# The first normalisation of a four-layer transformer: rows turned before they are normalised, mean and power applied behind the turn

## The chip, the cores and the metric

The program runs on all eight cores of one Trainium2 chip. Each core takes four of the 32 sequences and shares nothing with the others, so the cores run the same instructions on other data. The metric is device time in microseconds (us) of the slowest core, as a median over runs. A profile shows one execution; its stretches are counted in us from the first instruction of the core.

## The reference, cut to what matters

The input `x` is 32 sequences of 128 tokens of 128 numbers. Four layers follow one another, each an attention to a context of 77 keys and then a feed-forward block, with a residual sum and a layer norm ahead of each block:

```python
def _layernorm(x, axis=-1, eps=1e-05):
    m = jnp.mean(x, axis=axis, keepdims=True)
    v = jnp.var(x, axis=axis, keepdims=True)
    return (x - m) / jnp.sqrt(v + eps)
...
x = x + _L0_xattn_ref(_layernorm(x, axis=-1), ctx_1024, mask_BxSxS2_if1, L0_xattn_Wq, ...)
x = x + _L0_ffn_ref(_layernorm(x, axis=-1), L0_ffn_W_in, L0_ffn_b_in, L0_ffn_W_out)
...
```

The change touches the very first of these layer norms and what follows it in `_L0_xattn_ref`: the query `q` is a product of the normalised rows with `Wq`, the keys `k` and the values `v` are products of the context `ctx_1024` with `Wk` and `Wv`, there are 16 heads of 8 numbers, and the scores are `q` times `k` per head.

## The kernel before, in words

A core keeps its four sequences on chip throughout (`x_stream`, tokens on the partitions), in two pairs of sequences, pair 0 and pair 1. Each phase of the program is a class with one method for each engine, and the engines run their lists in the order in which the phases stand in `build`; semaphores are the only tie between engines. Nothing is scheduled by a tool: the order on each engine is the order of the code.

What sets the work at the start is the following.

- SyncE issues the loads in one queue: the rows of pair 0, the pack `w_first` (an identity matrix, `w_q`, `w_k`, two biases and a mask that says which rows belong to which head), the turned context `ctxT`, the pack `w_rest` (`w_v`, `w_o`), pair 1, and then the weights of later phases.
- GpSimd (`Start.gpsimd`) clears small constants, then the buffers `head_qT` and `head_powers`, then `x_placed_v` and `x_natural` (`HeadsContext.clear`), and then computes the power: `Chip.power` adds the epsilon to the variance (L255) and raises it to -1/2 (L260, into `ln_rstd`).
- VectorE (`Start.vector`) clears `x_v`, waits for the rows, takes their statistics (`Chip.statistics`, L244 and L249), waits for the power, and normalises the two sequences (`Chip.normalise`, L268, into `xn`). Then `fill_ones` writes seven small pieces of ones into `x_v` (L460).
- TensorE (`Start.tensor`) runs 23 products of zeros (`keep_clock`, L230), whose result nobody reads, and then the head of `HeadsAttention.tensor`: it turns the two normalised sequences (`Chip.turn`, L277), makes the keys from `ctxT` (`make_k`, L466), the query from the turned rows (`project_q`, L670), the values (`make_v`, L492), and then the scores (`scores`, L684).
- ScalarE loads its table, copies the turned rows out of the accumulators (`take_turned`, L284, into `xnT`), takes the keys with their bias (`take_k`, L473, into `x_kT`), and half of the query's pieces (L772); VectorE takes the other half (L782). Behind `take_k`, GpSimd multiplies the keys of a sequence with the mask of heads (`own`, L482, into `x_own_kT`).

The scores of the first half of the heads of sequence 0 wait for three things, which the code says in three lines (L677 to L679):

```python
pe.wait_ge(buf.q_by_act, 2 * nth(self.run, j // PAIR) - 1 + half)
pe.wait_ge(buf.q_by_vector, 2 * nth(self.run, j // PAIR) - 1 + half)
pe.wait_ge(self.context.own_ready, j + 1)
```

For the first scores this is one piece of the query from each of ScalarE and VectorE, and the first multiplied keys from GpSimd. Everything behind goes through these scores: the maxima, the powers, the turned powers, the sums and the next layers.

Of the kernel before, what the change touches and what calls it, by code (L numbers as in the profile page):

```python
# [171 lines left out]
class Chip:  # L172
# [5 lines left out]
    def __init__(self, nc, top, dram):  # L178
        self.nc, self.top, self.dram = nc, top, dram
        sb, sem = self.sb, self.sem  # L180
        self.x = sb("x_stream", [128, SEQS, DIM])
        self.stats = sb("ln_stats", [128, SEQS, 6])
        self.mean_var = sb("ln_mean_var", [128, SEQS, 2])
        self.shifted = sb("ln_shifted_var", [128, SEQS])
        self.rstd = sb("ln_rstd", [128, SEQS])
        self.xn = sb("xn", [128, SEQS, DIM])
        self.xnT = sb("xnT", [128, COLS])
        self.outT = sb("outT", [128, COLS])
        self.idle = sb("idle", [128, 128], BF16)
        self.ident16 = sb("ident16", [128, 128], BF16)  # L190
        self.minus_half = sb("minus_half", [128, SEQS])
        self.rms_eps = sb("rms_eps", [128, SEQS])
        self.ln_eps = sb("ln_eps", [128, SEQS])

        self.wide = [sb("wide0", [128, 8, COLS]), sb("wide1", [128, MOE_CHUNKS + 1, COLS])]
        self.carrier, self.settles = sb("carrier", [128, 8]), 0
        self.act_carrier = sb("act_carrier", [128, 1])
        self.ctxT = sb("ctxT", [128, SEQS, SPAN])
        self.ctx = sb("ctx", [KEYS, SEQS, DIM])
        self.bank = top.enter_context(nc.psum_tensor("bank", [128, 8, 512], F32))  # L200
        self.w = {name: Packed(nc, top, dram, name, BF16 if name == "masks16" else F32)
                  for name in PACKS}
        self.w["x0"] = InTwo(self.w["first"], self.w["rest"])
        self.w["x1"] = InTwo(self.w["x1"], self.w["x1"])
        self.x_in = [sem(f"x_in{g}") for g in PAIRS]
        self.ident = self.w["first"]["ident"]
        self.ident16_ready = sem("ident16_ready")
        self.ctxT_in, self.ctx_in, self.consts_set = sem("ctxT_in"), sem("ctx_in"), sem("consts_set")

        self.updated, self.measured, self.merged, self.var_ready = (  # L210
            sem("updated"), sem("measured"), sem("merged"), sem("var_ready"))
        self.rstd_ready, self.xn_ready, self.turned, self.xnT_ready = (
            sem("rstd_ready"), sem("xn_ready"), sem("turned"), sem("xnT_ready"))
        self.outT_ready, self.out_turned = sem("outT_ready"), sem("out_turned")

    def sb(self, name, shape, dt=F32):
        return self.top.enter_context(self.nc.sbuf_tensor(name, shape, dt))
# [92 lines left out]
class Phase:  # L310


    def sync(self, sp):
        pass
# [14 lines left out]
class Start(Phase):  # L329


    def __init__(self, chip, x0, x1, attention, context):
        self.chip, self.x0, self.x1, self.attention, self.context = chip, x0, x1, attention, context

    def sync(self, sp):
        chip, d = self.chip, self.chip.dram
        sp.dma_start(chip.x[:, seqs(0), :], d["x"][seqs(0), :, :].rearrange("b t d -> t b d"))\
# [19 lines left out]

    def tensor(self, pe):

        pe.wait_ge(self.chip.consts_set, 1)  # L360
        self.chip.keep_clock(pe, 23, TURN[1])

    def scalar(self, act):
        act.wait_ge(self.chip.consts_set, 2)
        self.chip.load_table(ACT.Exp)

    def vector(self, dve):
        self.x0.fill_zeros(self.chip.nc.vector)
        dve.wait_ge(self.chip.x_in[0], 16)
        self.chip.statistics(dve, 0, 0)  # L370
        self.chip.normalise(dve, 0, 0)

    def gpsimd(self, pool):
        chip, nc = self.chip, self.chip.nc
# [2 lines left out]
        nc.gpsimd.memset(chip.rms_eps[:, :], RMS_EPS).then_inc(chip.consts_set, 1)  # L377
        nc.gpsimd.memset(chip.ln_eps[:, :], LN_EPS).then_inc(chip.consts_set, 1)
        self.attention.fill(pool)
        self.x0.clear(nc.gpsimd)  # L380
        pool.wait_ge(chip.consts_set, 4)
        chip.power(pool, 0, 0)


class HeadsContext:
# [242 lines left out]
class HeadsAttention(Phase):  # L628
# [177 lines left out]
    def tensor(self, pe):  # L806
# [57 lines left out]
            last.then_inc(self.buf.heads_summed, 1)  # L864

        if not self.follows:
            self.w.wait(pe)
            chip.turn(pe, self.p, 0, self.turn_bank(0))
            self.context.make_k(pe)
            self.project_q(pe, 0)  # L870
            self.context.make_v(pe)
        pe.wait_ge(buf.filled, 2)
# [46 lines left out]
    def scalar(self, act):  # L919
# [39 lines left out]
                "p (h c) -> p h c", h=HEADS)).then_inc(self.buf.sums_taken, 1)  # L959

        if not self.follows:
            chip.take_turned(act, self.p, 0, self.turn_bank(0))
            self.context.take_k(act)
            act.wait_ge(buf.filled, 1)
            self.take_q_by_act(act, 0)
# [47 lines left out]
    def vector(self, dve):  # L1013
        chip, nc, buf = self.chip, self.chip.nc, self.buf

        if not self.follows:
            self.w.wait(dve)
            dve.wait_ge(buf.filled, 1)
            self.context.fill_ones(nc.vector, dve)
            self.take_q_by_vector(dve, 0)  # L1020
            dve.wait_ge(chip.x_in[1], 16)
            chip.statistics(dve, 0, 1)
# [741 lines left out]
class SlotAttention(Phase):  # L1764
# [13 lines left out]
    def __init__(self, chip, p, context, x3, mix):  # L1778
# [15 lines left out]
        (self.h_ready, self.squared, self.squares_summed, self.energy_ready, self.rms_ready,  # L1794
         self.rms_spread, self.q_made, self.q_taken, self.hidden_made, self.hidden_taken,
         self.scaled, self.scores_ready, self.scores_taken, self.offset_ready, self.powers_ready,
         self.inverted, self.shares_ready, self.updates_made, self.summed, self.mixed_ready,
         self.update_turned, self.update_ready, self.r_made, self.new_made, self.z_made,
         self.r_ready, self.z_ready, self.rest_ready, self.driven, self.drive_ready,
         self.new_ready, self.kept, self.out_turned) = (  # L1800
# [1 line left out]
                "h_ready", "squared", "squares_summed", "energy_ready", "rms_ready", "rms_spread",  # L1802
                "q_made", "q_taken", "hidden_made", "hidden_taken", "scaled", "scores_ready",
                "scores_taken", "offset_ready", "powers_ready", "inverted", "shares_ready",
                "updates_made", "summed", "mixed_ready", "update_turned", "update_ready", "r_made",
# [1123 lines left out]
```

## Time and profile before

| what | us |
|---|---|
| median of 3 runs | 202.82 (202.52 to 203.0) |
| the profiled execution, its own time | 202.51 |
| span of its slowest core, core 0 | 200.7 |
| spans of its other cores | 200.4 to 200.6 |

The profiled execution took 202.51 us, 1.8 us more than the span of its slowest core. It is 0.31 us below the median of the runs. Busy shares of the span on core 0 are 91% for TensorE, 69% for VectorE, 53% for ScalarE and 27% for GpSimd. These are averages over the whole program; the change lies within the first 9 us, where the share of each engine is another, so the start is read from its own stretch: which wait ends last ahead of each step.

### The profile page before, as it was taken

The numbers are of one execution on the slowest core, as the hardware profiler recorded it, in microseconds if no ns is written. First come the engines' busy times: TensorE is split into PE (matmuls) and PEld (weight loads), VectorE is DVE, ScalarE is ACT, GpSimd is POOL, SyncE is SP. The second block draws the span as 40 slices with busy tenths as digits, with TensorE's granted clock in tenths as the row PEclk, the third lists the DMA queues.
The fourth block names the chain that finished last, engine by engine and source line by source line (L and its number), as shares of the span: only waits on it lengthen the run. The fifth ranks groups of instructions, "written<-read, shape, count | busy, mean of one in ns | idle before, by whom it ended". The sixth has DMA issues, their size and how long they took to land.

```text
span 200.7 us, 3504 instructions; the slowest of 8 cores (200.4 to 200.7 us)
## 1 busy us (share of the span) xinstructions
PE 183.5 (91%) x1132; PEld 146.6 (73%) x1132; DVE 138.0 (69%) x473; ACT 107.3 (53%) x288; POOL 53.3 (27%) x105
## 2 busy tenths in 40 slices
PE   8889998999999978999998998999989878998993
PEld 5568897878887857878875878877767665367772
DVE  2596677497678789987497985367666594966723
ACT  2566656835345854655586652747667441542241
POOL 8354361010003022654010011203103018361110
PEclk9999999999999999999999999999999999999998
DMA  5951997000000000000000000000000000000001
GB/s 94 288 179 23 319 306 235 12 0 0 0 3 0 2 2 3 0 0 2 3 0 0 2 3 0 0 0 3 0 0 2 2 3 0 0 0 0 5 0 52
DMA packets 4546, 7.74 MB, mean 39 GB/s; under 512 B 1763, under 2 KB 3555, under 8 KB 4144
## 3 DMA queue, kind: packets, MB, share of 16 engines
q1 hardware_dynamic: 4528, 7.52, 12.6%
q8 instruction: 9, 0.15, 0.3%
q14 instruction: 9, 0.07, 0.1%
HBM read 6.90 MB, written 0.26 MB: 36 GB/s over the span
## 4 chain that ended last, share of the span: by engine, by line
PE 64%; DVE 19%; ACT 5%; POOL 5%; issue 5%; POOLq 0%; DVEq 0%; ACTq 0%
PE bank L1116 7%; PE bank L1135 6%; PE bank L684 6%; PE bank L851 6%; PE bank L1493 4%; PE bank L821 3%; PE bank L1462 2%; PE bank L277 2%; PE bank L1126 2%; DVE xn L268 2%; PE bank L1856 2%; DVE head_below L706 2%; PE bank L1826 2%; DVE head_largest L711 2%; PE bank L1848 1%
## 5 line engine op out<-in xcount | busy, mean ns | idle before, releaser
L255 POOL TENSOR_TENSOR ln_shifted_var<-ln_mean_var,ln_eps 128x2 f32<-128x2 f32 x16 | 3.2, 202 | 72.1 <-DVE ln_mean_var L249 71.0
L1187 ACT ACTIVATE wide<-bank,w_tree_in 128x256 f32<-128x256 f32 (+1 forms) x32 | 13.5, 470 | 13.3 <-DVE tree_decide L1221 13.3
L951 ACT COPY head_powersT<-bank 128x384 f32<-128x384 f32 (+1 forms) x32 | 13.5, 433 | 12.5 <-PE bank L821 10.1
L684 PE MATMUL bank<-x_own_kT,head_qT 128*128 128x308 f32 x64 | 19.4, 427 | 0.9 <-DVE head_below L729 0.6
L851 PE MATMUL bank<-x_placed_v,head_powersT 128*128 128x36 f32 (+1 forms) x140 | 18.2, 269 | 0.0
L230 PE MATMUL bank<-idle 128*128 128x256 bf16 x120 | 17.3, 294 | 1.0 <-POOL rms_eps L377 1.0
L851 PEld LDWEIGHTS bank<-x_placed_v,head_powersT 128*128 128x128 f32 (+1 forms) x140 | 17.7, 191 | 0.4
L1116 PE MATMUL bank<-xnT,w_tree_in 128*128 128x256 f32 (+1 forms) x64 | 17.1, 384 | 0.0
L1135 PE MATMUL bank<-wide,w_tree_out 128*128 128x256 f32 (+1 forms) x64 | 16.5, 379 | 0.0
L230 PEld LDWEIGHTS bank<-idle 128*128 128x128 bf16 x120 | 12.6, 106 | 3.4 <-POOL rms_eps L377 1.0
L1232 DVE SCALAR_TENSOR_TENSOR wide<-bank,w_tree_in,wide 128x256 f32<-128x256 f32 (+1 forms) x32 | 14.1, 479 | 1.3 <-PE bank L1126 0.6
L821 PE MATMUL bank<-w_first,head_powers 128*128 128x128 f32 (+1 forms) x70 | 12.3, 280 | 2.0 <-issue 1.1
L684 PEld LDWEIGHTS bank<-x_own_kT,head_qT 128*128 128x128 f32 x64 | 11.1, 190 | 4.0 <-issue 1.2
L1116 PEld LDWEIGHTS bank<-xnT,w_tree_in 128*128 128x128 f32 (+1 forms) x64 | 11.4, 189 | 2.3 <-ACT wide L1187 1.0
L268 DVE TENSOR_SCALAR xn<-x_stream,ln_mean_var,ln_rstd 128x128 f32<-128x128 f32 x32 | 9.5, 341 | 4.6 <-POOL ln_rstd L260 4.6
L1135 PEld LDWEIGHTS bank<-wide,w_tree_out 128*128 128x128 f32 (+1 forms) x64 | 10.9, 190 | 1.0
L1221 DVE TENSOR_SCALAR tree_decide<-bank,w_tree_in 128x256 bf16<-128x256 f32 x16 | 7.7, 479 | 5.8 <-PE bank L1116 5.8
L821 PEld LDWEIGHTS bank<-w_first,head_powers 128*128 128x128 f32 (+1 forms) x70 | 8.4, 147 | 4.4 <-ACT head_powers L940 1.5
L260 POOL TENSOR_TENSOR ln_rstd<-ln_shifted_var,minus_half 128x2 f32<-128x2 f32 x16 | 11.2, 698 | 1.3
L940 ACT ACTIVATE head_powers<-head_below 128x616 f32<-128x616 f32 x14 | 10.1, 721 | 1.7 <-DVE head_below L722 1.0
L1462 PE MATMUL bank<-xnT,w_moe 128*128 128x256 f32 x36 | 9.9, 394 | 0.0
L725 DVE TENSOR_REDUCE head_largest<-bank 128x8 f32<-128x616 f32 x8 | 6.4, 798 | 5.1 <-PE bank L684 5.1
(280 smaller groups left out, 424.4 us busy)
## 6 DMA issues: line engine op xcount, KB each, us to landing
w_moe<-in_moe SPq DMA_DIRECT2D x1, 1184.0 KB, 10.5
w_tree_in<-in_tree_in SPq DMA_DIRECT2D x1, 1029.0 KB, 9.1
w_tree_out<-in_tree_out SPq DMA_DIRECT2D x1, 1024.0 KB, 5.4
w_gated<-in_gated SPq DMA_DIRECT2D x1, 776.0 KB, 12.2
w_slots<-in_slots SPq DMA_DIRECT2D x1, 580.0 KB, 6.9
w_masks<-in_masks SPq DMA_DIRECT2D x1, 335.8 KB, 9.5
w_x<-in_x SPq DMA_DIRECT2D x1, 323.5 KB, 5.6
x_stream<-in_x SPq DMA_DIRECT2D x2, 128.0 KB, 3.6
```

The lines of the kernel that those rows point to most:

```text
L230: self.nc.tensor.matmul(self.bank[:, bank, cols(0)], self.idle[:, :], self.idle[:, 0:1].broadcast_to([128, PAIR * TOK]), start=True, stop= ...
L260: self.nc.gpsimd.tensor_tensor(out=self.rstd[:, seqs(g)], in0=self.shifted[:, seqs(g)], in1=self.minus_half[:, seqs(g)], op=ALU.pow).then_ ...
L268: last = self.nc.vector.tensor_scalar(self.xn[:, j, :], self.x[:, j, :], self.mean_var[:, j, 0:1], self.rstd[:, j:j + 1], ALU.subtract, AL ...
L684: last = chip.nc.tensor.matmul(chip.bank[:, self.SCORES + quad, 0:QUAD * KEYS], buf.qT[:, quad, seq(j)], self.context.own_kT[:, j, :, :] . ...
L821: last = nc.tensor.transpose(bank[0:m, self.TURNED + g, at * TOK:(at + 1) * TOK], powers[:, 128 * c:128 * c + m], chip.ident[:, :])
L851: last = nc.tensor.matmul(bank[:, self.SUMS, to:to + self.WIDTH].rearrange("p (h d) -> p h d", d=HEAD_DIM + 1), buf.powersT[0:m, part, at ...
L951: nc.scalar.copy(buf.powersT[:, q % QUADS, 0:size], bank[:, self.TURNED + g, 0:size])\
L1116: nc.tensor.matmul(bank[0:m, self.IN + k % self.IN_BANKS, cols(0)], w_in[:, at:at + m], chip.xnT[:, cols(g)], start=True, stop=True)\
L1135: nc.tensor.matmul(bank[:, self.OUT[g], cols(0)], w_out[0:m, t, c, :], self.masked[0:m, k % self.BUFFERS, cols(g)], start=(k % self.PER == ...
L1187: nc.scalar.activation(self.act_of[0:m, k % self.BUFFERS, cols(g)], bank[0:m, self.IN + k % self.IN_BANKS, cols(0)], ACT.Silu, bias=b_in[0 ...
L1232: nc.vector.scalar_tensor_tensor(out=self.masked[0:m, k % self.BUFFERS, cols(g)], in0=bank[0:m, self.COUNT + c, cols(0)], scalar=target[0: ...
L1462: nc.tensor.matmul(bank[:, self.up_bank(m), cols(0)], w["w_up"][:, self.order[n], :], chip.xnT[:, cols(g)], start=True, stop=True).then_in ...
```

## The change

The first pair of sequences is turned raw, as a plain product with the identity, as soon as the rows and `w_first` are there. Behind it in the same accumulators come two products that subtract the mean of each token (a column of means, repeated, times a negated identity that ScalarE makes). ScalarE copies this into `xn`, now with tokens along the free axis. The power of each token is spread over the partitions by two more products into another bank, and VectorE multiplies the two into `xnT`. GpSimd computes the power ahead of its two clears. The keys' product stands between the mean's products and the spread's, and thus ahead of the query's. `fill_ones` moves ahead of the multiplication on VectorE, and the 23 products of zeros become 17. Later layer norms stay as they were. One semaphore is added and an unused one goes.

```diff
 class Start(Phase):
...
+    TURNED, SPREAD = 3, 2
...
     def tensor(self, pe):
-        pe.wait_ge(self.chip.consts_set, 1)
-        self.chip.keep_clock(pe, 23, TURN[1])
+        pe.wait_ge(chip.consts_set, 1)
+        chip.keep_clock(pe, 17, TURN[1])
+        chip.w["first"].wait(pe)
+        pe.wait_ge(chip.x_in[0], 16)
+        for j in PAIRS:
+            nc.tensor.matmul(bank[:, self.TURNED, seq(j)], chip.x[:, j, :], chip.ident[:, :],
+                             start=(j == 0), stop=False)
+        pe.wait_ge(chip.merged, 1)
+        pe.wait_ge(chip.consts_set, 5)
+        for j in PAIRS:
+            last = nc.tensor.matmul(bank[:, self.TURNED, seq(j)],
+                                    chip.mean_var[:, j, 0:1].broadcast_to([128, 128]),
+                                    chip.minus_ident[:, :], start=False, stop=(j == 1))
+        last.then_inc(chip.turned, 1)
+        self.x0.make_k(pe)
+        pe.wait_ge(chip.rstd_ready, 1)
+        for j in PAIRS:
+            last = nc.tensor.matmul(bank[:, self.SPREAD, seq(j)],
+                                    chip.rstd[:, j:j + 1].broadcast_to([128, 128]),
+                                    chip.ident[:, :], start=True, stop=True)
+        last.then_inc(chip.rstd_spread, 1)
...
     def scalar(self, act):
...
         self.chip.load_table(ACT.Exp)
+        chip.w["first"].wait(act)
+        act.wait_ge(chip.consts_set, 4)
+        nc.scalar.mul(chip.minus_ident[:, :], chip.ident[:, :], -1.0).then_inc(chip.consts_set, 1)
+        act.wait_ge(chip.turned, 1)
+        nc.scalar.copy(self.centred(), chip.bank[:, self.TURNED, cols(0)])\
+            .then_inc(chip.xn_ready, 1)
...
     def vector(self, dve):
...
-        self.chip.statistics(dve, 0, 0)
-        self.chip.normalise(dve, 0, 0)
+        chip.statistics(dve, 0, 0)
+        self.x0.fill_ones(chip.nc.vector, dve)
+        dve.wait_ge(chip.xn_ready, 1)
+        dve.wait_ge(chip.rstd_spread, 1)
+        chip.nc.vector.tensor_tensor(out=chip.xnT[:, cols(0)], in0=self.centred(),
+                                     in1=chip.bank[:, self.SPREAD, cols(0)], op=ALU.mult)\
+            .then_inc(chip.xnT_ready, 1)
...
     def gpsimd(self, pool):
...
         self.attention.fill(pool)
-        self.x0.clear(nc.gpsimd)
         pool.wait_ge(chip.consts_set, 4)
         chip.power(pool, 0, 0)
+        self.x0.clear(nc.gpsimd)
...
 class HeadsAttention(Phase):
...
     def tensor(self, pe):
...
         if not self.follows:
-            self.w.wait(pe)
-            chip.turn(pe, self.p, 0, self.turn_bank(0))
-            self.context.make_k(pe)
             self.project_q(pe, 0)
...
     def scalar(self, act):
...
         if not self.follows:
-            chip.take_turned(act, self.p, 0, self.turn_bank(0))
             self.context.take_k(act)
...
     def vector(self, dve):
...
-            self.context.fill_ones(nc.vector, dve)
             self.take_q_by_vector(dve, 0)
```

TensorE's list at the start of the program stood so before, from the last products of zeros to the first scores (`bank` are the accumulators, the brackets name the semaphores that a row waits for):

```order
L230 MATMUL bank<-idle 128x256 x22
L277 MATMUL bank<-w_first,xn 128x128 [waits xn_ready,w_first_loaded]
L277 MATMUL bank<-w_first,xn 128x128
L466 MATMUL bank<-ctxT,w_first 128x308 [waits ctxT_in,w_first_loaded]
L670 MATMUL bank<-xnT,w_first 128x256 [waits xnT_ready]
L492 MATMUL bank<-w_rest,ctxT 96x128 [waits w_rest_loaded]
```

The query's product (L670) stands right behind the keys' (L466), and its operand `xnT` comes from ScalarE's copy of the two turns. In the changed kernel the same place on TensorE reads so:

```order
L232 MATMUL bank<-idle 128x256 x16
L375 MATMUL bank<-w_first,x_stream 128x128 [waits x_in0,w_first_loaded]
L375 MATMUL bank<-w_first,x_stream 128x128
L380 MATMUL bank<-minus_ident,ln_mean_var 128x128 [waits consts_set,merged]
L380 MATMUL bank<-minus_ident,ln_mean_var 128x128
L508 MATMUL bank<-ctxT,w_first 128x308 [waits ctxT_in,w_first_loaded]
L387 MATMUL bank<-w_first,ln_rstd 128x128 [waits rstd_ready]
L387 MATMUL bank<-w_first,ln_rstd 128x128
L712 MATMUL bank<-xnT,w_first 128x256 [waits xnT_ready]
L534 MATMUL bank<-w_rest,ctxT 96x128 [waits w_rest_loaded]
```

The wait for `ctxT` (L508) now stands ahead of the two products that spread the power (L387), and these, with a multiplication on VectorE behind them, stand ahead of the query's product (L712). VectorE's list had, from the statistics to the pieces of the query, before:

```order
L249 BN_AGGR ln_mean_var<-ln_stats 128x2 x2
L268 TENSOR_SCALAR xn<-x_stream,ln_mean_var,ln_rstd 128x128 [waits rstd_ready]
L268 TENSOR_SCALAR xn<-x_stream,ln_mean_var,ln_rstd 128x128
L460 MEMSET x_v 96x4 [waits x0_filled,head_filled,w_first_loaded]
L460 MEMSET x_v 32x4 [waits x0_filled]
L460 MEMSET x_v 64x4 [waits x0_filled] x2
L460 MEMSET x_v 32x4 [waits x0_filled] x2
L460 MEMSET x_v 64x4 [waits x0_filled]
L782 TENSOR_SCALAR head_qT<-bank,w_first 32x256 [waits head_q_made,x0_filled]
```

The normalisation waits for GpSimd alone, and the seven small clears follow it. Now it has:

```order
L251 BN_AGGR ln_mean_var<-ln_stats 128x2 x2
L502 MEMSET x_v 96x4 [waits x0_filled]
L502 MEMSET x_v 32x4 [waits x0_filled]
L502 MEMSET x_v 64x4 [waits x0_filled] x2
L502 MEMSET x_v 32x4 [waits x0_filled] x2
L502 MEMSET x_v 64x4 [waits x0_filled]
L411 TENSOR_TENSOR xnT<-xn,bank 128x256 [waits rstd_spread,xn_ready,x0_filled]
L824 TENSOR_SCALAR head_qT<-bank,w_first 32x256 [waits head_q_made,head_filled,w_first_loaded]
```

The small clears come first, and the one multiplication behind them (L411) waits for ScalarE's copy and for TensorE's spread.

## Rows read from the trace of the kernel before

**Rows 1.** The page, core 0: span, and busy us with share of the span.
```profile
span 200.7 us, 3504 instructions; the slowest of 8 cores (200.4 to 200.7 us)
PE 183.5 (91%) x1132; PEld 146.6 (73%) x1132; DVE 138.0 (69%) x473; ACT 107.3 (53%) x288; POOL 53.3 (27%) x105
```

**Rows 2.** Chain of waits, core 0, 0 to 22 us: start us, us, what.
```profile
4.70 0.70 POOL ln_rstd L260
...
8.36 0.50 DVE head_qT L782
...
8.87 1.27 PE bank L684 x4
...
14.27 1.50 PE bank L860 x12
```

**Rows 3.** Timeline, core 0: start us, us, engine, line, operation [idle before <-releaser].
```profile
6.49 0.76 PE L466 MATMUL bank<-ctxT,w_first 128*128 128x308 f32 x2
7.08 0.66 PE L670 MATMUL bank<-xnT,w_first 128*128 128x256 f32 x2
7.58 1.04 PE L492 MATMUL bank<-w_rest,ctxT 128*96 128x128 f32 x8
8.85 2.31 PE L684 MATMUL bank<-x_own_kT,head_qT 128*128 128x308 f32 x8 [0.24 <-DVE head_qT L782]
...
3.50 0.15 DVE L249 BATCH_NORM_AGGREGATE ln_mean_var<-ln_stats 128x2 f32<-128x6 f32 x1
5.97 0.82 DVE L460 MEMSET x_v<- 96x4 f32 x7
7.85 1.00 DVE L782 TENSOR_SCALAR head_qT<-bank,w_first 32x256 f32<-32x256 f32 x2 [1.06 <-PE bank L670]
...
4.43 0.19 POOL L255 TENSOR_TENSOR ln_shifted_var<-ln_mean_var,ln_eps 128x2 f32<-128x2 f32 x1
8.01 1.36 POOL L482 TENSOR_TENSOR x_own_kT<-x_kT,w_first 128x308 f32<-128x308 f32 x2 [2.62 <-ACT x_kT L473]
```

**Rows 4.** Timeline, core 2, TensorE and GpSimd, 6 to 10 us.
```profile
6.42 0.69 PE L466 MATMUL bank<-ctxT,w_first 128*128 128x308 f32 x2
7.04 0.70 PE L670 MATMUL bank<-xnT,w_first 128*128 128x256 f32 x2
8.71 1.53 PE L684 MATMUL bank<-x_own_kT,head_qT 128*128 128x308 f32 x5
...
7.87 1.36 POOL L482 TENSOR_TENSOR x_own_kT<-x_kT,w_first 128x308 f32<-128x308 f32 x2 [2.48 <-ACT x_kT L473]
```

**Rows 5.** SyncE's queue, core 0: start us and us of the issue.
```profile
1.22 0.45 SPq L106 DMA_DIRECT2D w_first<-in_first  x1
1.72 0.43 SPq L340 DMA_DIRECT2D ctxT<-in_ctxT  x1
```

**Rows 6.** DMA issues, core 0: KB, us from issue to landing.
```profile
w_first<-in_first SPq DMA_DIRECT2D x1, 195.0 KB, 3.1
ctxT<-in_ctxT SPq DMA_DIRECT2D x1, 192.0 KB, 4.6
x_stream<-in_x SPq DMA_DIRECT2D x1, 128.0 KB, 2.1
```

**Rows 7.** The same on core 2.
```profile
w_first<-in_first SPq DMA_DIRECT2D x1, 195.0 KB, 3.7
ctxT<-in_ctxT SPq DMA_DIRECT2D x1, 192.0 KB, 3.9
```

**Rows 8.** The same on core 1.
```profile
w_first<-in_first SPq DMA_DIRECT2D x1, 195.0 KB, 4.0
```

**Rows 9.** Groups by line and shape, whole span, core 0: busy us, mean ns of one.
```profile
L303 DVE TENSOR_TENSOR x_stream<-bank,x_stream 128x256 f32<-128x256 f32 x10 | 4.2, 419 | 3.6 <-PE bank L1493 1.6 <-PE bank L2290 1.2 <-PE bank L763 0.4
L284 ACT COPY xnT<-bank 128x256 f32<-128x256 f32 x8 | 3.0, 372 | 7.4 <-PE bank L277 7.3
```

**Rows 10.** Products of zeros, core 2, 0 to 6 us: ns min/median/max, first and last start.
```profile
L230 PE MATMUL bank<-idle x23: 275/421/421, 1.0 to 5.6; 128*128 128x256 bf16 x23
```

More of the change, by code:

```diff
@@ L193, in __init__ @@
         self.ln_eps = sb("ln_eps", [128, SEQS])
+        self.minus_ident = sb("minus_ident", [128, 128])
         self.wide = [sb("wide0", [128, 8, COLS]), sb("wide1", [128, MOE_CHUNKS + 1, COLS])]
@@ L214, in __init__ @@
         self.outT_ready, self.out_turned = sem("outT_ready"), sem("out_turned")
+        self.rstd_spread = sem("rstd_spread")
     def sb(self, name, shape, dt=F32):
@@ L333, in __init__, with centred @@
         self.chip, self.x0, self.x1, self.attention, self.context = chip, x0, x1, attention, context
+    TURNED, SPREAD = 3, 2
+    def centred(self):
+        return self.chip.xn[:, seqs(0), :].rearrange("p b d -> p (b d)")
     def sync(self, sp):
@@ L358, in tensor @@
     def tensor(self, pe):
-        pe.wait_ge(self.chip.consts_set, 1)
-        self.chip.keep_clock(pe, 23, TURN[1])
+        chip, nc = self.chip, self.chip.nc
+        bank = chip.bank
+        pe.wait_ge(chip.consts_set, 1)
[19 more added lines that the diff above has]
+        last.then_inc(chip.rstd_spread, 1)
     def scalar(self, act):
@@ L365, in scalar @@
         self.chip.load_table(ACT.Exp)
+        chip, nc = self.chip, self.chip.nc
+        chip.w["first"].wait(act)
[4 more added lines that the diff above has]
+            .then_inc(chip.xn_ready, 1)
     def vector(self, dve):
@@ L369, in vector @@
         dve.wait_ge(self.chip.x_in[0], 16)
-        self.chip.statistics(dve, 0, 0)
-        self.chip.normalise(dve, 0, 0)
+        chip = self.chip
+        chip.statistics(dve, 0, 0)
[5 more added lines that the diff above has]
+            .then_inc(chip.xnT_ready, 1)
     def gpsimd(self, pool):
@@ L1796, in __init__ @@
          self.scaled, self.scores_ready, self.scores_taken, self.offset_ready, self.powers_ready,
-         self.inverted, self.shares_ready, self.updates_made, self.summed, self.mixed_ready,
+         self.inverted, self.shares_ready, self.updates_made, self.mixed_ready,
          self.update_turned, self.update_ready, self.r_made, self.new_made, self.z_made,
@@ L1804, in __init__ @@
                 "scores_taken", "offset_ready", "powers_ready", "inverted", "shares_ready",
-                "updates_made", "summed", "mixed_ready", "update_turned", "update_ready", "r_made",
+                "updates_made", "mixed_ready", "update_turned", "update_ready", "r_made",
                 "new_made", "z_made", "r_ready", "z_ready", "rest_ready", "driven", "drive_ready",
```

## The prediction, made before the changed kernel ran

> **What bounds the kernel now.** I read the page first, then the chain of waits in the first 22 us, then the timelines of that stretch engine by engine on several cores, then the transfers. Span and busy shares [rows 1] say that TensorE works 91% of the time. In the chain [rows 2] TensorE goes on without a pause from 14.27 us, where the first sums begin. So what the start costs is carried to the end in full: a shift of the first scores (L684) is a shift of the span, and no later idle time takes it up.
>
> Ahead of those scores the chain [rows 2] is GpSimd's power (4.70 to 5.40), the normalisation, the turn, the keys' product, the query's product, VectorE's second piece of the query (8.36 to 8.86), and the scores at 8.87. The last link is to be doubted. The first scores need only the first pieces of the query, and VectorE's first piece is half of its 1.00 us, done at 7.85 + 0.50 = 8.35 [rows 3]. They also need the first of GpSimd's two multiplied keys, half of 1.36 us: on core 0 done at 8.01 + 0.68 = 8.69, and the scores start at 8.85 [rows 3]; on core 2 at 7.87 + 0.68 = 8.55, and the scores start at 8.71 [rows 4]. On both cores the scores follow the keys by 0.16 us, although core 2's query starts only 0.04 us before core 0's (7.04 and 7.08 [rows 3, 4]) and its scores 0.14 us. So what ends last now is **the keys' path**, and the query has slack. Taking the same 0.16 us from the query's first piece to the scores, the query alone would have let them start at 7.08 + 1.27 + 0.16 = 8.51 on core 0, which is 0.34 us of slack, and at 8.47 on core 2, which is 0.24 us.
>
> **The change part by part.** I call K the start of the keys' product and work out where K and the query come to lie.
>
> *GpSimd's power ahead of the clears.* The statistics are done at 3.50 + 0.15 = 3.65 [rows 3]. The power's two steps run from 4.43 [rows 3] to 5.40 [rows 2], 0.97 us; with the clears gone from ahead of them they can run from about 3.7 to 4.7. Nothing uses these 0.7 us: the spread stands behind the keys' product, which comes later (below). The clears themselves are wanted by SyncE's copies of the values, whose product ends at 7.58 + 1.04 = 8.62 [rows 3]; hidden. If that cover went, they would cost the same 0.7 us at most. No transfer is moved in SyncE's queue.
>
> *The seven small clears on VectorE* take 0.82 us [rows 3] and now run from about 3.7 to 4.5, where VectorE was waiting; nothing.
>
> *Six products of zeros fewer.* At the slow spacing (23 starts from 1.0 to 5.6, so 0.21 us each [rows 10]) the seventeenth ends near 4.7; the next work waits for `w_first` anyway on most cores.
>
> *The raw turn and the mean.* Four products of 128 columns, for which the values' four products of 128 columns stand: 1.04 us from first start to last end [rows 3]. They wait for `w_first`, which is issued at 1.22 [rows 5] and lands 3.1 us later on core 0, so at 4.32 [rows 6], at 4.92 on core 2 [rows 7] and at 5.22 on core 1 [rows 8]. On core 0 the products of zeros last a little longer, to 4.7. So the mean's products end near 5.8 on core 0, 6.1 on core 2, 6.3 on core 1. The negated identity on ScalarE starts with the raw turn and is shorter than the 372 ns of a copy twice its width [rows 9], against some 0.45 us for the raw turn; hidden. ScalarE's copy into `xn`, 372 ns [rows 9], runs beside the keys' product and the spread; hidden.
>
> *The keys' product* waits for `ctxT` besides. It is issued at 1.72 [rows 5] and lands 4.6 us later on core 0, at 6.32 [rows 6], and 3.9 us later on core 2, at 5.62 [rows 7]. Before, this was covered: the turn ended just then (core 0's keys start at 6.49 [rows 3], core 2's at 6.42 [rows 4]). So K is about 6.4 on core 0, by the transfer, and about 6.1 on core 2, by the mean's products. It has gained 0.1 to 0.3 us, no more.
>
> The Trainium skill, "DMA: Bandwidth & Descriptors", section "Anatomy of one DMA — SWDGE (gpsimd) path", gives a transfer 2.0 us fixed and its bytes over 436 GB/s, for GpSimd's path. By that, an estimate, `ctxT` would take 2.0 + 0.45 us and land at 4.2, the mean's products alone would set K on core 0 at 5.8, and the sum there would be 0.1 us. The trace comes close for the first rows, 2.1 us for 128 KB where the estimate is 2.3, and not for `ctxT`, third in its queue, with 4.6 us [rows 6]; the row is used, and the estimate is a case of the first rival below.
>
> *From K to the query.* Four products of 308 columns take 2.31 us [rows 3], so one occupies TensorE for some 0.53; two of 128 columns for the spread then take 0.60 to their visible end (half of the values' group plus the tail that their last pass keeps); VectorE answers a product 0.11 us after its end (7.74 to 7.85 [rows 3]) and needs 419 ns for an element-wise step of this shape out of the accumulators [rows 9]; TensorE follows 0.09 later. The query starts at K + 0.53 + 0.60 + 0.11 + 0.42 + 0.09 = K + 1.75. In the kernel before it was K + 0.6 (6.49 to 7.08). This is the price: **spread and multiplication now stand between keys and query**, about 1.1 us, on a path that had 0.3 us of slack.
>
> *From the query to the scores* it is 1.27 + 0.16 = 1.43 us, as before. By the query the scores start at K + 3.18. By the keys they could start at K + 2.3 (8.01 − 6.49 = 1.52, or 1.45 on core 2, then 0.68 and 0.16). So the query becomes the last to arrive. Core 0: 6.4 + 3.18 = 9.58 against 8.85, +0.73 us. Core 2: 6.1 + 3.18 = 9.28 against 8.71, +0.57 us. The two K are good to 0.1, and I take **+0.6 us**, the lower part of what they give, since the core that comes last in the next run need not be the one with the latest transfer. Behind the query everything keeps its order: values, the second pair's statistics on VectorE, the second keys. They shift together.
>
> The unknown costs: the spread with a repeated column, bounded by 0.52 us (half of the values' group, no tail) and 0.76 us (the keys' product with its 308 columns [rows 3]); the multiplication, between 372 ns (the copy [rows 9]) and 500 ns (a piece of the query [rows 3]). Together these make ±0.25 us. K on the worst core makes another ±0.2.
>
> The profiled execution was 202.51 (a span of 200.7 [rows 1] and 1.8 around it that the change leaves alone), 0.31 below the median of the runs. So its like would be 203.1; on the median of the runs, 202.82, which I forecast, it is 203.4 us. What a measurement of this kernel can tell from no change is about 0.2%, 0.4 us.
>
> **The rivals.** *Not slower: the cover holds.* If K comes by 5.6 on the late cores, the scores at K + 3.18 are no later than they were (8.85 − 3.18 = 5.67 on core 0, 5.53 on core 2). For it: where `w_first` lands at 4.32, the mean's products could be done by 5.5, and on core 2 `ctxT` is there at 5.62; another run may have both on every core. Against it: no core looked at has both early, and the slowest of eight counts. With K between 5.4 and 5.8 the shift is −0.3 to +0.1: 202.6 to 202.9. A clear gain needs K below 5.3 on every core.
>
> *TensorE at its lower clock level.* The products of zeros are there to raise it. On core 2 they took 421 ns at first, the lower of the two levels (1.2 GHz), and 275 at the end, the upper (2.4 GHz), and more than half of them were of the slow kind [rows 10]; 17 of them end at 4.7 and then comes a gap until `w_first`. If the level rises only after the query, the four products of turn and mean, the keys, the spread and the query take about twice as long: +0.9, +0.5, +0.45 and +0.4 us, some of the first hidden by `ctxT`. That is 1.4 to 2.3 us more: 204.8 to 205.7. Against it: the gap is short, and the new products are work as well.
>
> **How the numbers follow.** Forecast 58 in 100: 0.3 to 1.0 us slower, 203.0 to 203.9 with the spread of the runs; 6 of these lie within 0.2%. The cover that holds, 32: 24 within 0.2%, 8 faster, where early transfers and a good run fall together. Lower level, 8, all slower. Two are left for something faster that I don't see. Faster 0.10, same 0.30, slower 0.60. The range runs from 202.6, the cover's end, to 204.2, the forecast's upper end with 0.2 us for a run that is late and a late switch on one core; the lower level's rest and the gains stay outside.
>
> **What would show it.** Right: the keys' product starts at 6.0 to 6.5, on core 0 straight behind `ctxT`; the power is ready near 4.7 and unused for over 2 us; the spread ends 1.1 us after K; the query starts at 7.7 to 8.2; GpSimd's first keys are done well before the scores; the scores start at 9.2 to 9.6. Wrong: `ctxT` landing before 5.5; the query starting before 7.4; scores that still follow GpSimd's keys by 0.16 us; or the later stages taking up a shift that the scores show.

## The result, and the profile after

The changed kernel takes **204.72 us** in the median of twelve executions (203.21 to 225.84); the kernel before took 202.62 on the same chip. The ratio is 1.0075, with a 95% interval of 1.0058 to 1.0092: slower, by less than one per cent. On the median of 202.82 that is 204.3 us, where 203.4 was forecast and 204.2 was the end of the range. The sign was right. A second part of the loss, about 1.5 us where it strikes, was priced at nothing.

The ratio leaves out the three slow executions at 206.27, 206.41 and 225.84, which is why it is smaller than the ratio of the two medians, and since some executions have single cores at a lower granted clock (the kernel before itself took 204.06 on the chip of e5 to e8), a second measure stands beside the times: **the middle core**, the median span over all cores of all timed executions at a granted clock of 0.99 or more. For the kernel before it is 200.5 us on each chip of the experiments, for the changed one 201.1.

The page of the changed kernel, core 0, answers to [rows 1]:

```profile
span 202.8 us, 3514 instructions; the slowest of 8 cores (200.4 to 202.8 us)
...
PE 185.7 (92%) x1136; PEld 148.9 (73%) x1136; DVE 137.7 (68%) x472; ACT 107.8 (53%) x289; POOL 53.6 (26%) x105
```

The spans of all cores say more (core, span, mean granted clock):

```profile
core 0: 202.8 us, clock 1.000
core 1: 200.5 us, clock 1.000
core 2: 200.9 us, clock 1.000
core 3: 201.0 us, clock 0.997
core 4: 200.6 us, clock 0.997
core 5: 201.6 us, clock 1.000
core 6: 201.5 us, clock 1.000
core 7: 200.4 us, clock 1.000
```

Before, all eight lay within 0.3 us. Now they are spread over 2.4, and the metric takes the last. Core 2 is one of the quiet cores. Its timeline of TensorE answers to [rows 4] (start us, us, engine, line, operation, count, idle before and its releaser):

```profile
0.98 3.63 PE L232 MATMUL bank<-idle 128*128 128x256 bf16 x17 [0.98 <-POOL rms_eps L419]
5.13 0.71 PE L375 MATMUL bank<-w_first,x_stream 128*128 128x128 f32 x4 [0.52 <-DMA w_first<-in_first]
5.68 0.61 PE L380 MATMUL bank<-minus_ident,ln_mean_var 128*128 128x128 f32 x4
6.13 0.68 PE L508 MATMUL bank<-ctxT,w_first 128*128 128x308 f32 x2
6.65 0.60 PE L387 MATMUL bank<-w_first,ln_rstd 128*128 128x128 f32 x4
7.88 0.70 PE L712 MATMUL bank<-xnT,w_first 128*128 128x256 f32 x2 [0.62 <-DVE xnT L411]
8.41 1.04 PE L534 MATMUL bank<-w_rest,ctxT 128*96 128x128 f32 x8
9.45 2.31 PE L726 MATMUL bank<-x_own_kT,head_qT 128*128 128x308 f32 x8
```

Here the chain of the prediction can be read off: keys at 6.13, query 1.75 later at 7.88, scores at 9.45 where they stood at 8.71 [rows 4]. Now the same on core 0, beside [rows 3]:

```profile
0.98 3.81 PE L232 MATMUL bank<-idle 128*128 128x256 bf16 x17 [0.98 <-POOL rms_eps L419]
5.28 1.22 PE L375 MATMUL bank<-w_first,x_stream 128*128 128x128 f32 x4 [0.49 <-DMA w_first<-in_first]
6.30 1.06 PE L380 MATMUL bank<-minus_ident,ln_mean_var 128*128 128x128 f32 x4
7.15 1.23 PE L508 MATMUL bank<-ctxT,w_first 128*128 128x308 f32 x2
8.18 1.06 PE L387 MATMUL bank<-w_first,ln_rstd 128*128 128x128 f32 x4
9.85 0.74 PE L712 MATMUL bank<-xnT,w_first 128*128 128x256 f32 x2 [0.62 <-DVE xnT L411]
10.43 1.04 PE L534 MATMUL bank<-w_rest,ctxT 128*96 128x128 f32 x8
11.47 0.76 PE L726 MATMUL bank<-x_own_kT,head_qT 128*128 128x308 f32 x2
```

The same instructions take nearly twice as long (keys 1.23 against 0.68, turn 1.22 against 0.71), up to the query. That is TensorE's lower level, 1.2 GHz for 2.4, and the scores come at 11.47 for 8.85. The mean granted clock of the span, 1.000 above, does not show it: the durations of single rows do. In this execution, which cores are hit shows in the first row and the wait behind it together. On core 0 the seventeen products of zeros last 3.81 us, all at the slow spacing, and a wait of 0.49 us follows; core 5 has the same 3.81 and a wait of 0.40, and is at the lower level until 7.0. Core 3 has 3.81, too, but no wait:

```profile
0.98 3.81 PE L232 MATMUL bank<-idle 128*128 128x256 bf16 x17 [0.98 <-POOL rms_eps L419]
4.62 0.99 PE L375 MATMUL bank<-w_first,x_stream 128*128 128x128 f32 x4
```

Its level rises within the turn, and the mean's products take the 0.61 of core 2; on core 4, with 3.81 and no wait, the turn takes 0.76. On core 2 the zeros last 3.63, the last ones fast, and the wait of 0.52 us behind them did no harm; on core 6 they last 3.74, and a wait of 0.76 us did none either. It is not so in every kernel: in e2 cores with 3.81 and a wait of 1.38 us behind it turn in 0.41 us (cores 0, 4 and 6) or in 0.66 and 0.69 (cores 7 and 2).

In the nine executions that the ratio counts, 9 of 72 spans of a core reached 202 us, one in eight, but they lay in six of the nine: three executions took 203.21 to 203.25 (no core above 201.5), six 204.55 to 204.82. That all nine are cores with a late level is inferred from their size; the rows show it for core 0 of the profiled execution.

GpSimd and VectorE on core 0, from the timeline:

```profile
4.37 0.69 POOL L262 TENSOR_TENSOR ln_rstd<-ln_shifted_var,minus_half 128x2 f32<-128x2 f32 x1
...
9.38 0.42 DVE L411 TENSOR_TENSOR xnT<-xn,bank 128x256 f32<-128x256 f32 x1 [4.67 <-PE bank L387]
```

The power is there at 5.06, and TensorE first asks for it at 8.18.

### The profile page after: what moved, and what is told of

Its sections match the earlier page's. It is cut to its first block, busy times and chain, and to the rows that moved or that the text cites. A ratio compares the mean times of both kernels' runs of the same rounds, so it can differ in the third digit from the quotient of the medians.

```text
span 202.8 us, 3514 instructions; the slowest of 8 cores (200.4 to 202.8 us)
## 1 busy us (share of the span) xinstructions
PE 185.7 (92%) x1136; PEld 148.9 (73%) x1136; DVE 137.7 (68%) x472; ACT 107.8 (53%) x289; POOL 53.6 (26%) x105
## 4 chain that ended last, share of the span: by engine, by line
PE 64%; DVE 18%; ACT 6%; issue 4%; POOL 3%; DMA 2%; POOLq 0%; SPq 0%; DVEq 0%; ACTq 0%
PE bank L1153 7%; PE bank L1172 6%; PE bank L726 6%; PE bank L893 5%; PE bank L1530 4%; PE bank L863 3%; PE bank L1499 2%; DMA w_first<-in_first 2%; PE bank L279 2%; PE bank L1163 2%; DVE head_below L748 2%; PE bank L1893 2%; PE bank L1863 2%; DVE head_largest L753 2%; DVE xn L270 1%
## 5 line engine op out<-in xcount | busy, mean ns | idle before, releaser
L232 PE MATMUL bank<-idle 128*128 128x256 bf16 x114 | 16.5, 294 | 1.0 <-POOL rms_eps L419 1.0
L232 PEld LDWEIGHTS bank<-idle 128*128 128x128 bf16 x114 | 11.9, 105 | 3.1 <-POOL rms_eps L419 1.0
L270 DVE TENSOR_SCALAR xn<-x_stream,ln_mean_var,ln_rstd 128x128 f32<-128x128 f32 x30 | 8.9, 341 | 2.9 <-POOL ln_rstd L262 2.8
L1530 PE MATMUL bank<-w_moe,wide 128*128 128x128 f32 x72 | 9.7, 281 | 0.0
```

The lines of the kernel that those rows point to most:

```text
L232: self.nc.tensor.matmul(self.bank[:, bank, cols(0)], self.idle[:, :], self.idle[:, 0:1].broadcast_to([128, PAIR * TOK]), start=True, stop= ...
L1530: last = nc.tensor.matmul(bank[:, self.OUT[g], seq(a)], self.units[:, k, seq(j)], w["w_down"][:, k, :], start=(n == 0 and a == 0), stop=(n ...
```

## The experiments

| label | what differs | median us | ratio, 95% interval | middle core |
|---|---|---|---|---|
| the change | | 204.72 | 1.0075 (1.0058 to 1.0092) | 201.1 |
| e1 | the change with 23 products of zeros | 203.68 | 1.0055 (1.0034 to 1.0075) | 201.4 |
| e2 | before with 17 | 204.66 | 1.0103 (1.0070 to 1.0136) | 201.5 |
| e3 | the change, spread ahead of the keys | 203.98 | 1.0045 (1.0014 to 1.0076) | 200.4 |
| e4 | e3 with 23 | 203.14 | 1.0018 (1.0008 to 1.0028) | 200.6 |
| e5 | before, power ahead of the clears | 204.46 | 1.0028 (0.9998 to 1.0059) | 200.9 |
| e6 | e3 with 20 | 203.99 | 1.0000 (0.9963 to 1.0038) | 200.4 |
| e7 | e5 with 20 | 204.41 | 1.0024 (0.9996 to 1.0052) | 201.4 |
| e8 | e7, `ctxT` loaded by ScalarE | 206.82 | 1.0153 (1.0115 to 1.0191) | 203.2 |
| e9 | e5, clears behind the normalised rows | 202.68 | 1.0003 (0.9987 to 1.0019) | 200.5 |
| e10 | e9 with 21 | 202.70 | 1.0008 (0.9990 to 1.0026) | 200.4 |
| e11 | e1, clears ahead of the power again | 203.58 | 1.0041 (1.0026 to 1.0056) | 201.2 |
| e12 | before, one VectorE instruction more | 202.20 | 0.9973 (0.9957 to 0.9988) | 200.1 |

Ratios are to the kernel before on the same chip; medians of different chips (e1 to e4, e5 to e8, e9 to e12) are not to be compared with one another.

**e1: the six products of zeros put back.**

```diff
-        chip.keep_clock(pe, 17, TURN[1])
+        chip.keep_clock(pe, 23, TURN[1])
```

> The changed kernel with 23 products of zeros instead of 17, nothing else. Theory A (two costs: the query behind keys, spread and multiplication on every core, +0.5 us; and, on the core that comes last, TensorE's lower clock level kept past 5.6 us, +1.5 to 2 us more, because the zeros stop before w_first is there): the level rises on all cores by 6 us, no core's span is above 201.7, the median falls to about 203.2, and the scores still start near 9.3 on most cores. Theory B (the level alone, the order costs nothing): 202.6. Theory C (the transfers land later in the changed kernel, and the zeros have no part in it): still about 204.7, with single cores at 202.8 and more.

The slow cores are nearly gone: in seven executions one core reached 203.1, the others 200.7 to 202.1. But the middle core is no better (201.4), since where the zeros are slow, 23 of them last to 6.07 and the raw turn stands behind them. On core 2 `w_first` is there long before, and the turn starts at 5.87, the keys at 7.14, the scores at 10.46. So 17 zeros leave the level down on some cores, and 23 delay the turn on others.

**e2: only the zeros taken from the kernel before.**

```diff
-        self.chip.keep_clock(pe, 23, TURN[1])
+        self.chip.keep_clock(pe, 17, TURN[1])
```

> The kernel before with 17 products of zeros instead of 23, nothing else. Theory A: the same loss of the clock level without any of the new products: single cores at 202.5 or above in most runs, median about 204.5, other cores at 200.5. Theory D (the level is kept low by the new products or by their waits, the number of zeros does not matter): 202.6, as before. Theory C: 202.6.

This one number costs the old kernel 1.0%. TensorE on core 3, from the timeline:

```profile
0.98 3.34 PE L230 MATMUL bank<-idle 128*128 128x256 bf16 x17 [0.98 <-POOL rms_eps L377]
6.17 0.41 PE L277 MATMUL bank<-w_first,xn 128*128 128x128 f32 x2 [1.85 <-DVE xn L268]
6.42 0.69 PE L466 MATMUL bank<-ctxT,w_first 128*128 128x308 f32 x2
7.04 1.20 PE L670 MATMUL bank<-xnT,w_first 128*128 128x256 f32 x2
8.04 1.92 PE L492 MATMUL bank<-w_rest,ctxT 128*96 128x128 f32 x8
```

The zeros end at the upper level here (3.34 us for 17), TensorE waits 1.85 us, turn and keys still run at it (0.69 as in [rows 4]), and then the query takes 1.20 for 0.70 and the values 1.92 for 1.04 [rows 3, 4]. The level fell behind the wait, after work had begun again. So the zeros bridge a wait in the old kernel, too, and their number is a term of its own.

**e3: the spread ahead of the keys' product**, with 17 zeros.

```diff
-        self.x0.make_k(pe)
         pe.wait_ge(chip.rstd_ready, 1)
...
         last.then_inc(chip.rstd_spread, 1)
+        self.x0.make_k(pe)
```

> The changed kernel with the spread's two products ahead of the keys' product, 17 zeros as in the change. Theory A: the order's cost shrinks, since spread and multiplication run while ctxT is awaited: cores at the upper level fall from about 201.0 to about 200.7, the query starts within 0.8 us of the keys; the cores at the lower level stay near 202.5, so the median is 204.2 to 204.5. Theory E (the order costs nothing, the slow query comes from the mean's products): no change from 204.7 and 201.0.

The order's cost goes: the middle core falls by 0.7 us. Core 4, from TensorE's timeline:

```profile
5.62 0.61 PE L386 MATMUL bank<-w_first,ln_rstd 128*128 128x128 f32 x4
6.25 0.76 PE L508 MATMUL bank<-ctxT,w_first 128*128 128x308 f32 x2
6.85 0.70 PE L712 MATMUL bank<-xnT,w_first 128*128 128x256 f32 x2
7.39 1.04 PE L534 MATMUL bank<-w_rest,ctxT 128*96 128x128 f32 x8
8.61 1.79 PE L726 MATMUL bank<-x_own_kT,head_qT 128*128 128x308 f32 x6 [0.18 <-ACT head_qT L814]
```

The query follows the keys by 0.60 us, as before the change, and VectorE's multiplication lies beneath the keys' product. The scores come 2.36 behind the keys, where the keys' own path, by the prediction, needs 2.3. On the other seven cores the query follows by 0.78 or 0.79, and the scores start where the values' product ends, again 2.35 or 2.36 behind the keys. The median stays at 203.98 all the same: executions take either 202.63 to 202.78, or 203.92 to 204.46 with a core at 202.1 to 202.7. That the level was late on those is inferred, as above: the profiled execution is one of the short ones.

**e4: e3 with 23 zeros.**

```diff
-        chip.keep_clock(pe, 17, TURN[1])
+        chip.keep_clock(pe, 23, TURN[1])
```

> Both: the spread ahead of the keys' product and 23 zeros. Theory A: both costs go, no core above 201.3, median 202.5 to 203.0, within 0.2% of the kernel before. Theory B: 202.6, the same as e1_zeros23. Theory C: about 204.7.

No core reaches 202 in any execution (at most 201.5). Against e1, the same zeros in the other order, the median falls by 0.54 us and the middle core by 0.8. With both parts mended 1.0075 has become 1.0018. The late cores that are left have the slow zeros ahead of the turn (core 5: zeros to 6.07, turn at 5.87, scores at 9.90).

**e5: only GpSimd's order, in the kernel before.**

```diff
-        self.x0.clear(nc.gpsimd)
         pool.wait_ge(chip.consts_set, 4)
         chip.power(pool, 0, 0)
+        self.x0.clear(nc.gpsimd)
```

> The kernel before with one part of the change: GpSimd's power ahead of its clears. Theory A (the keys' path bounds the scores, and ctxT and the zeros bound the keys): the power ends near 4.7 to 5.3, the normalised rows are there by 5.9, the turn starts at 5.6 to 5.9 behind the zeros instead of 6.17, and the keys' product follows it or ctxT; single cores 0.1 to 0.4 us shorter, the last core hardly: 202.3 to 202.6. Theory F (the power bounds the start, as the chain of waits of the kernel before says): the whole 0.7 us is gained, 201.9 to 202.1.

The power is done at 4.66 instead of 5.40, and nothing is gained: VectorE's normalisation, next to GpSimd's clear on core 0 (timeline), is

```profile
4.70 1.51 DVE L268 TENSOR_SCALAR xn<-x_stream,ln_mean_var,ln_rstd 128x128 f32<-128x128 f32 x2 [1.15 <-POOL ln_rstd L260]
...
4.62 1.29 POOL L451 MEMSET x_placed_v<- 128x1440 f32 x1
```

1.51 us where it took 0.60 before. The clears that used to run ahead of it now run beside it, and so on all eight cores (1.50 or 1.51). The power came 0.7 us earlier, and the normalisation gave 0.9 back.

**e6 and e7: a number of zeros between**, 20, in e3 and in e5 (the same line as in e1 and e2).

> The changed kernel with the spread ahead of the keys' product and 20 zeros, between the 17 and the 23 already run. Theory A: 20 zeros end by about 5.4 where the level is low, so that they delay the raw turn less than 23 and leave a gap of at most 0.2 us: no core near 202, last core near 200.9, median 202.5 to 202.8. If the level needs all 23: some runs with a core at 202.0 to 202.5, as with 17, and a median above 203.

> The kernel before with the power ahead of the clears and 20 zeros, so that the zeros end when the normalised rows are there. Theory A: the turn starts at 5.5 on most cores, the keys' product is set by ctxT (5.7 to 6.4), the query has slack: cores at 200.0 to 200.6, median 202.1 to 202.4, faster than the kernel before. If a gap of some tenths after 20 zeros already loses the level: single cores at 201.5 and above, median over 203.

In e6 the middle core is at 200.4, but in 3 of 12 executions a core still comes at 202.9 to 203.0 with its granted clock at 1.000. In e7 the clears again lie beside the normalisation, and the level is lost as well (core 6: keys 1.24 us for 0.69). With the raw turn, none of 17, 20 and 23 serves all cores: the level rises at another time on each (in e4 the 23 products of zeros last from 3.97 to 5.09 us).

**e8: `ctxT` out of SyncE's queue**, in e7.

```diff
-        sp.dma_start(chip.ctxT[:, :, :], d["ctxT"][:, :, :]).then_inc(chip.ctxT_in, 16)
...
     def scalar(self, act):
+        act.dma_start(self.chip.ctxT[:, :, :], self.chip.dram["ctxT"][:, :, :])\
+            .then_inc(self.chip.ctxT_in, 16)
```

> e7_before_power_zeros20 with ctxT issued by ScalarE ahead of its table load, not third in SyncE's queue. Theory A (the keys wait for ctxT): ctxT lands before 5.2, the keys follow the turn at once, the scores start at 8.2 to 8.5, the last core gains another 0.1 to 0.3 us: 201.9 to 202.3. Rival (the transfers share their engines, so what ctxT gains w_first or the rows lose): w_first lands 0.5 us or more later, the turn starts later, no gain or a loss of up to 0.5 us.

`ctxT` lands 2.7 to 3.5 us after its issue, by then ahead of need, and the rows, which everything waits for, come later in turn: on core 1 the statistics begin at 4.90, on the others at 3.72 to 4.64, where before they began at 2.88 to 3.59. TensorE, idle for 1.9 to 3.2 us ahead of the turn, loses its level besides: the keys take 1.08 to 1.24 us on six cores. The time rises by 1.5%, of which the late rows and the lost level are not told apart. Here `ctxT` ahead of need was dearly bought.

**e9 and e10: e5's clears held back** until the rows are normalised; e10 with 21 zeros.

```diff
         chip.power(pool, 0, 0)
+        pool.wait_ge(chip.xn_ready, 1)
         self.x0.clear(nc.gpsimd)
```

> The kernel before with the power ahead of the clears, as in e5_before_power, and the clears held back until the normalised rows are there; 23 zeros. Theory G (in e5_before_power VectorE's normalisation took 1.51 us instead of 0.60 because GpSimd's clear ran beside it): the two normalisations take 0.60 us again, the turn starts at 5.4 to 5.9 behind the zeros, the keys' product is set by ctxT or the zeros, cores at 200.0 to 200.7, 0.1 to 0.4 us below the kernel before on cores at the upper level. Theory H (it was something else, such as the earlier start itself or traffic of the transfers): the normalisation stays near 1.5 us and the cores at 200.7 to 201.4, as in e5_before_power.

> The same with 21 zeros, which end by about 5.6 where the level is low. Theory G and A: the turn starts at 5.4 to 5.6 on every core, the keys' product is set by ctxT alone (5.7 to 6.5), cores at 200.0 to 200.5 and 0.1 us below e9_clears_behind_rows; no gap longer than 0.5 us, so hardly a core loses the level. If 21 are too few: single cores at 201.5 to 203, more often than with 23.

The rows of e9, core 0, that answer to e5's:

```profile
4.96 0.60 DVE L268 TENSOR_SCALAR xn<-x_stream,ln_mean_var,ln_rstd 128x128 f32<-128x128 f32 x2 [1.15 <-POOL ln_rstd L260]
...
5.62 1.30 POOL L452 MEMSET x_placed_v<- 128x1440 f32 x1 [0.70 <-DVE xn L268]
```

With the clear behind it the normalisation takes 0.60 again, so it was the clear. The turn comes at 5.56 to 6.45, for 6.17 before, but the late cores now wait for transfers: on core 1 the turn for `w_first`, to 6.45, on core 6 the keys for `ctxT`, to 6.95. The time is that of the kernel before, in both.

**e11: the power behind the clears again**, in e1.

```diff
+        self.x0.clear(nc.gpsimd)
         pool.wait_ge(chip.consts_set, 4)
         chip.power(pool, 0, 0)
-        self.x0.clear(nc.gpsimd)
```

> The changed kernel with 23 zeros, and GpSimd's clears back ahead of the power (one part of the change undone). Theory A (the power stands unused behind the keys' product): the power ends at 5.4, still ahead of the spread; cores at 201.0 to 201.9 and a ratio to the kernel before of 1.004 to 1.006, the same as e1_zeros23. Rival (the earlier power or the clears' new place matter here, too): cores 0.2 us or more away from e1_zeros23 in either direction.

1.0041 against 1.0055 in e1, within their intervals: in the changed kernel GpSimd's order shows no effect either way. In e1 the clears run while VectorE waits. In e11 they run from 3.00 on, beside VectorE's statistics and small clears, and these take what they take without them (0.48 and 0.81 us on core 0, 0.49 and 0.82 in e1).

**e12: one instruction more.** With the traces of before and of the change laid side by side, the shift of the start holds for a long time and then shrinks at one stroke. VectorE's statistics, core 2 of before:

```profile
124.14 0.18 DVE L249 BATCH_NORM_AGGREGATE ln_mean_var<-ln_stats 128x2 f32<-128x6 f32 x1
...
165.06 0.18 DVE L249 BATCH_NORM_AGGREGATE ln_mean_var<-ln_stats 128x2 f32<-128x6 f32 x1
```

and the same two on core 1 of the changed kernel:

```profile
124.60 0.18 DVE L251 BATCH_NORM_AGGREGATE ln_mean_var<-ln_stats 128x2 f32<-128x6 f32 x1
...
165.17 0.18 DVE L251 BATCH_NORM_AGGREGATE ln_mean_var<-ln_stats 128x2 f32<-128x6 f32 x1
```

0.46 us late becomes 0.11. In between, the chain of waits of before has, on core 2 (start us, us, what):

```profile
155.29 0.02 DVEq L2044
155.31 0.40 issue
155.71 0.43 DVE slots_scores L2045
```

and that of the changed kernel, core 2:

```profile
155.95 0.02 DVEq L2081
155.97 0.04 issue
156.01 0.43 DVE slots_scores L2082
```

A pause of 0.40 us, in which VectorE waits for nothing that the profile shows, stands on all eight cores of before, and on none of the changed kernel's. On cores 2 and 5 it is in every experiment on the old form (e2, e5, e7 to e10), late starts included, and in none on the new one (e1, e3, e4, e6, e11). Both kernels wrote that stage the same; what differs is the start, VectorE's list there among it. So the kernel before was given one instruction more, at the very start, where VectorE has nothing to do:

```diff
-        instructions.memset(flat, 0.0).then_inc(self.filled, 1)
+        half = flat.shape[1] // 2
+        instructions.memset(flat[:, 0:half], 0.0)
+        instructions.memset(flat[:, half:], 0.0).then_inc(self.filled, 1)
```

> The kernel before, with one VectorE instruction more: the first clear of x_v is split in two halves, at the very start, where VectorE waits for the rows. In all kernels of the old form VectorE stands still for 0.40 us ahead of its third product of slots_scores (L2045 there, near 155.3 us), on every core and whenever the start ended; in all kernels of the changed form it does not. Theory: that pause belongs to a place in VectorE's list of instructions, counted from its beginning. One instruction more moves the place one instruction ahead, beneath a multiplication that VectorE is then busy with: the pause goes (0.04 us there), spans fall by 0.36 to about 200.1, the time is 202.3 and the ratio 0.998, with the start as before (first scores at 8.7 to 8.9). Rival: the pause hangs on another engine or on the work itself. Then it is still 0.40 us, spans are 200.4 to 200.7 and the ratio is 1.000.

The chain of e12 at that place, core 2:

```profile
155.36 0.02 DVEq L2046
155.38 0.04 issue
155.42 0.43 DVE slots_scores L2047
```

The pause is gone on all eight cores, and the middle core is at 200.1, although the first scores come no earlier than before (8.71 to 9.17, before 8.71 to 8.85). **202.20 us, a ratio of 0.9973: the lowest ratio of the fourteen kernels**, below the kernel before and the change.

## Why the prediction was right in its sign, and which step failed

*What bounds the start.* It held that a shift of the first scores is a shift of the span, and that no later idle time takes it up. The first half of the program bears it out: core 1 of the change, 0.56 later at the scores than core 2 of before (9.27 against 8.71 [rows 4]), is 0.55 later at 33 us and 0.46 at 124. Then 0.36 us come back, but not by idle time that filled: a pause of the old kernel vanished. e12 shows that one instruction more on VectorE makes it vanish; that the change did it in the same way, since it altered that list, too, is inferred. This part of the result no argument about the start could give. It also hides a third of a microsecond of what the start lost: from one profile to the other, the median over the eight cores grew by 0.82 us at the first scores and by 0.45 in the span.

*The order on TensorE.* Keys to query was to take 1.75 us, and takes 1.75 on core 2 and 1.81 or 1.82 on cores 1, 3, 4 and 7. K was to be 6.1 on core 2, and is 6.13; on cores 1 and 7 the keys wait for `ctxT` (starts at 5.88 and 5.79). From query to scores 1.43 was taken as before, and it is 1.57 (7.88 to 9.45): the values' product, 0.53 behind the query and 1.04 long, now ends right where the scores start, and TensorE was forgotten as the last to be free. The five quiet cores have their scores 0.37 to 0.91 us later than they were, 0.62 in the mean, where 0.57 to 0.73 was worked out. e3 and e4 show the mechanism by undoing it: 0.7 and 0.8 us on the middle core.

*The step that failed: "Six products of zeros fewer"*, costed at nothing because "the next work waits for `w_first` anyway on most cores". The wait is there (0.52 us on core 2), but the zeros were not filling time, they raise TensorE's level, and on cores 0 and 5, where all 17 run slow and the wait stands behind them, the next work starts at the lower one. The rival had this mechanism and very nearly its price: 1.4 to 2.3 us more were worked out, and core 0 shows 11.47 against the 9.58 of the sum, 1.9 more, of which 0.75 lie ahead of the keys, 0.95 between keys and query (2.70 for 1.75) and 0.19 behind it. What was wrong was its chance, 8 in 100, argued from the rows of one core [rows 10] and from "the gap is short". A core is hit in about one of eight cases, but the slowest of eight counts: by the same rate that would be 66 in 100 executions, if the cores are independent, and it was six of nine. e1 and e2 show that it is the number of zeros.

*The late transfers.* Core 6, without a late level, has its scores at 10.26, since `w_first` took 4.2 us and `ctxT` 5.0; the forecast let core 0 carry the latest transfer with 6.4 for K, and on core 6 K came at 6.86. So that the three quiet executions, 203.21 to 203.25, meet the forecast of 203.4 is luck in part, as two misses work against each other: later cores than were worked out, and the pause that went. The first is read from the one profile; no rows of those three executions were kept.

*GpSimd's power.* It was to be ready near 4.7 and unused for over 2 us. It is ready at 5.06 on core 0, since the rows came later, and lies unused for 3.1; on core 2 it is 4.96, and 1.7. e11 shows no effect of it. "Hidden" for the clears holds in the changed kernel, and only there: e5 shows that beside a normalisation of the old form they cost that instruction pair 0.9 us, a cost of which the prediction had no term.

*The rest.* The seven small clears took 0.82 from 3.89; the multiplication 0.42; turn and mean 1.0 from first start to the keys on core 2 (5.13 to 6.13), where 1.04 was taken. The first rival, the cover that holds, needed K by 5.6 on the late cores; the earliest is 5.79.

## What to carry to other kernels

Work that only keeps the clock up is not free to cut where something else waits anyway: ask what level the first real instruction finds, on the core that warms last, and turn a chance for one core into one for eight. Ahead of a product that waits for several inputs, let the path with the extra hop go first; the path with slack can bear to be second. And lay two traces side by side to the end, for a change of a few instructions can move a pause elsewhere that is as large as what is being studied.

## What the runs showed of the hardware

**VectorE beside GpSimd.** Two normalisations of 128x128 from SBUF to SBUF took 0.60 us alone and 1.51 beside a clear by GpSimd (e5, e9), so they end at 6.21 where the clear ends at 5.91. The Trainium skill, "SBUF — State Buffer", section "SBUF: two separate sides", says that VectorE, in some forms of instruction, and GpSimd need one port pair, that an instruction holds it to its end, and that the other engine stands still meanwhile. The trace agrees: in e5 on core 0 each of VectorE's two instructions lasts until behind the clear's end (1.44 and 1.25 us, from 4.7 and 5.0), where they take 0.35 and 0.34 in e9. Not every form is hit: the statistics and the small clears beside the same clear kept their time (e11).

**The level falls late.** In e2 TensorE, idle for 1.85 us, began again at the upper level (two turns, keys at 0.69) and dropped only at the query (1.20 for 0.70).

**A pause with an address.** 0.40 us on VectorE ahead of one instruction, on every core, became 0.04 by one more instruction 155 us earlier (e12). The Trainium skill, "Runtime: NRT & Kernel Launch", section "Instruction fetch mechanics", says that an engine's instructions are refilled in blocks of 256, at a cost that is mostly hidden where a block begins. That the pause is such a border, which the shift put beneath other work, would fit; the runs show only that it hangs on the place in the list. Other pauses of the chain did not move: 0.34 us on ScalarE, at 32.56 on core 2 of before, and 0.68 on VectorE, at 76.45. The second stays in e12, ahead of the same instruction, though VectorE's list is one longer there, so it is hardly of the same kind; what the two are is open.
